# Row-tiled attention scores with keys of four heads, and compact softmax sums in every batch

### What is the reference?

```python
q = rope(layernorm(x) @ wq.T + bq)      # second attention: no biases
k = rope(ctx @ wk.T + bk)
v = ctx @ wv.T + bv
scores = einsum('bqhd,bkhd->bhqk', q, k) / sqrt(head_dim)
attn = softmax(scores, axis=-1)
x = x + einsum('bhqk,bkhd->bqhd', attn, v) @ wo.T + bo
```

### Which lines change?

- The score matmul contracts only the 32 or 64 feature rows of its four heads (a row tile of TensorE). The keys are written once for all batches, with each head at its place among four (`four_heads`, a new constant mask), instead of 512 wide once per batch. The rounded keys for the maxima stay as they were.
- From batch 1 on two scores are issued one after the other, then their two subtractions, then (in the first pair) the spread of the reciprocals of the batch before, then two products for the maxima.
- Compact sums, compact reciprocals and the spread are used in all batches of both attentions.
- VectorE scales the values of an earlier batch between the two halves of its maxima; ScalarE copies the spread behind the second exponential of a batch, not the first.
- In the opening of the first attention the maxima's products and the first scores come ahead of the transposes of batch 1's tokens, and ScalarE rounds batch 0's queries ahead of copying those tokens.

```diff
-        k_bd = sb("k_bd", [P, B, 512])
+        k_bd = sb("k_bd", [P, B, P])
...
+        def four_heads(engine, L):
+
+            o = k_bd[:, :, :].rearrange("p b (h k) -> p b h k", h=4)
+            return engine.tensor_tensor(o, k_rot[:, :, None, :].to_broadcast([P, B, 4, KV]),
+                                        k32(f"four{L.a}")[:, None, :, None].to_broadcast([P, B, 4, KV]), ALU.mult)
...
-            nc.tensor.matmul(score_bank[v % 2][:, :], k_bd[:, b, g * P:(g + 1) * P], q_t[b % 2][:, :],
+            rows_g = slice(g * L.cols, (g + 1) * L.cols)
+            nc.tensor.matmul(score_bank[v % 2][:, :], k_bd[rows_g, b, :], q_t[b % 2][rows_g, :],
                              start=True, stop=False)
...
-                if summing and few(L, b):
+                if summing:
...
-            pe_transpose_tokens(pe, n, 1, sum_bank)
             if L.a == 1:
+                pe_transpose_tokens(pe, n, 1, sum_bank)
                 keep_clock(KEEP_RAMP[0], TX)
             keys_ready(0)
             for i in range(L.hg):
                 pe_max_scores(pe, L, 0, i)
             for g in range(2):
                 pe_scores(pe, L, 0, g)
+            if L.a == 0:
+                pe_transpose_tokens(pe, n, 1, sum_bank)
...
                     for g in range(2, L.hg):
                         pe_scores(pe, L, 0, g)
+                    for g in range(2, L.hg):
                         pe_subtract_maxima(pe, L, 0, g)
...
-                    for g in range(L.hg):
-                        pe_scores(pe, L, b, g)
-                        pe_subtract_maxima(pe, L, b, g)
-                        if g == 0 and few(L, b - 1):
+                    for pair in range(0, L.hg, 2):
+                        for g in (pair, pair + 1):
+                            pe_scores(pe, L, b, g)
+                        for g in (pair, pair + 1):
+                            pe_subtract_maxima(pe, L, b, g)
+                        if pair == 0:
                             pe_spread(pe, L, b - 1)
                         if b + 1 < B:
-                            pe_max_scores(pe, L, b + 1, g)
+                            for g in (pair, pair + 1):
+                                pe_max_scores(pe, L, b + 1, g)
...
-            tokens(1)
-            rounded_q(0)
-            if L.a == 1:
+            if L.a == 0:
+                rounded_q(0)
+                tokens(1)
+            else:
+                tokens(1)
+                rounded_q(0)
                 act_rough(act, n, 2)
...
-                    if g == 0 and b >= 1 and few(L, b - 1):
+                    if g == 1 and b >= 1:
                         act_spread(act, L, b - 1)
...
                 for i in range(L.hg):
+                    if i == L.hg // 2 and b >= 2:
+                        scale(b - 2)
...
             for b in range(B):
-                if b >= 1 and few(L, b - 1):
-                    scale(b - 1)
                 if b + 1 < B:
                     maximum(b + 1)
+                else:
+                    scale(b - 1)
                 if 1 <= b < B - 1:
                     residual(b - 1)
                 if b + 2 < B:
                     query(b + 2)
-                if few(L, b):
-                    invert(b)
-                else:
-                    normalise(b)
+                invert(b)
...
             def keys(L):
                 pool.wait_ge(L.k_rot_ready, 1)
+                four_heads(P_, L).then_inc(L.k_bd_pool, 1)
                 for b in range(B):
-                    for dst in (k_bdr, k_bd):
-                        spread_keys(P_, L, b, dst).then_inc(L.k_bd_pool, 1)
+                    spread_keys(P_, L, b).then_inc(L.k_bd_pool, 1)
```

More of the change, by code:

```diff
@@ L56, in columns @@
     return out, at
-C32, C32_W = columns(ident=P, head0=16, head1=8, bv=P, ones=P, vmask0=P, vmask1=P, expert=P, crow=8)
+C32, C32_W = columns(ident=P, head0=16, head1=8, four0=4, four1=4, bv=P, ones=P, vmask0=P, vmask1=P, expert=P, crow=8)
 CSUM, CSUM_W = columns(sum0=P, sum1=2 * 32, spread0=4 * P, spread1=4 * P)
@@ L426, in dve_first_keys @@
             dve.wait_ge(L.k_rot_ready, 1)
-            spread_keys(nc.vector, L, 0, k_bdr).then_inc(L.k_bd_dve, 1)
+            spread_keys(nc.vector, L, 0).then_inc(L.k_bd_dve, 1)
         def dve_values(dve, L):
@@ L435, in dve_values, with spread_keys @@
             nc.vector.tensor_tensor(v_bd[:, :, :], vp, mask, ALU.mult).then_inc(L.v_bd_ready, 1)
-        def spread_keys(engine, L, b, dst):
-            o = dst[:, b, 0:L.heads * KV].rearrange("p (h k) -> p h k", h=L.heads)
+        def four_heads(engine, L):
+            o = k_bd[:, :, :].rearrange("p b (h k) -> p b h k", h=4)
+            return engine.tensor_tensor(o, k_rot[:, :, None, :].to_broadcast([P, B, 4, KV]),
+                                        k32(f"four{L.a}")[:, None, :, None].to_broadcast([P, B, 4, KV]), ALU.mult)
+        def spread_keys(engine, L, b):
+            o = k_bdr[:, b, 0:L.heads * KV].rearrange("p (h k) -> p h k", h=L.heads)
             return engine.tensor_tensor(o, k_rot[:, b:b + 1, :].to_broadcast([P, L.heads, KV]),
@@ L520, in pe_subtract_maxima @@
                              start=False, stop=True).then_inc(L.scores_ready, 1)
[L524 to L528, removed]
         def pe_spread(pe, L, b):
@@ L539, in act_spread @@
         def act_spread(act, L, b):
-            act.wait_ge(L.spread_psum, few_count(L, b))
+            act.wait_ge(L.spread_psum, b + 1)
             if b >= 1:
@@ L570, in pe_values @@
                     pe.wait_ge(L.probs_ready, L.hg * b + g + 1)
[L571 to L575, removed]
+                    last = nc.tensor.matmul(dst[g * L.cols:(g + 1) * L.cols, :], v_bd[:, b, g * L.cols:(g + 1) * L.cols],
+                                            probs[(L.hg * b + g) % 4][:, :], start=True, stop=True)
+                last.then_inc(L.ctx_ready, 1)
         def pe_project_out(pe, L, b):
@@ L596, in keys_ready @@
                 else:
-                    pe.wait_ge(L.k_bd_pool, 2 * b + 1 if L.a == 0 else 2 * (b + 1))
+                    pe.wait_ge(L.k_bd_pool, b + 1 if L.a == 0 else b + 2)
             pe_transpose_tokens(pe, n, 0, TX)
@@ L752, in maximum @@
                 nc.vector.tensor_tensor(lo, m_max[:, :, 0:L.heads], hi, ALU.subtract).then_inc(L.m_ready, 1)
[L754 to L761, removed]
             def invert(b):
@@ L768, in scale @@
             def scale(b):
-                dve.wait_ge(L.spread_ready, few_count(L, b))
+                dve.wait_ge(L.spread_ready, b + 1)
                 nc.vector.tensor_tensor(att_t[b % 2][:, :], (last_ctx if b == B - 1 else ctx_bank)[:, :], recip[:, :],
@@ L799, in dve_attention @@
                     query(b + 2)
-                if few(L, b):
-                    invert(b)
-                else:
-                    normalise(b)
+                invert(b)
             if L.a == 0:
-                dve.wait_ge(L.k_bd_pool, 2 * B - 1)
+                dve.wait_ge(L.k_bd_pool, B)
                 dve_rotate_keys(dve, chain, att[1])
@@ L905, in _ @@
             pool.wait_ge(att[0].k_rot_ready, 1)
-            spread_keys(P_, att[0], 0, k_bd).then_inc(att[0].k_bd_pool, 1)
+            four_heads(P_, att[0]).then_inc(att[0].k_bd_pool, 1)
             for b in range(1, B):
@@ L909, in _ @@
                     pool_normalise(pool, chain, x_in, 0, b)
-                for dst in (k_bdr, k_bd):
-                    spread_keys(P_, att[0], b, dst).then_inc(att[0].k_bd_pool, 1)
+                spread_keys(P_, att[0], b).then_inc(att[0].k_bd_pool, 1)
             pool.wait_ge(load["b_row"], 16)
@@ L1494, in _constants @@
         put(c32, C32, f"head{a}", p[:, None] // hd[a] == np.arange(HEADS[a])[None, :])
+        put(c32, C32, f"four{a}", (p[:, None] // hd[a]) % 4 == np.arange(4)[None, :])
         put(c32, C32, f"vmask{a}", (ke[None, :] // hd[a]) % 4 == p[:, None] // KV)
```

### Where does the old version spend its time?

The page is one execution under the profiler, slowest core; times in us unless marked ns, Lnnn a source line. Parts: engine busy times, 40 slices in busy tenths (PEclk is TensorE's granted clock), DMA queues, the critical chain, the costliest instruction groups (busy, mean ns, idle before and its releaser), DMA issues.

```text
span 231.9 us, 3239 instructions
## 1 busy us (share of the span) xinstructions
PE 176.3 (76%) x1165; PEld 113.6 (49%) x1172; DVE 137.1 (59%) x373; ACT 65.4 (28%) x151; POOL 100.5 (43%) x141
## 2 busy tenths in 40 slices
PE   5779899999988696876885598460058889999971
PEld 4753435353683584343364497350054445564661
DVE  0877799999462668878001030223669776866675
ACT  2311615344144043000041252240001342344340
POOL 3092899325056100000676657688004324074371
PEclk9997999999999889999799599796558999999998
DMA  6999999940103100000122112278650000000013
GB/s 169 399 372 427 406 406 300 295 127 4 47 0 93 11 4 0 3 0 0 35 52 60 36 33 58 33 207 215 194 179 0 0 1 3 0 0 3 0 45 137
DMA packets 19696, 25.25 MB, mean 109 GB/s; under 512 B 3937, under 2 KB 15841, under 8 KB 18913
## 3 DMA queue, kind: packets, MB, share of 16 engines
q1 hardware_dynamic: 17184, 22.09, 26.9%
q0 software_dynamic: 1920, 2.16, 5.0%
q10 hardware_dynamic: 576, 0.80, 1.1%
HBM read 17.65 MB, written 7.41 MB: 108 GB/s over the span
## 4 chain that ended last, share of the span: by engine, by line
PE 29%; issue 21%; POOL 18%; DVE 18%; DMA 8%; ACT 4%; DVEq 0%; ACTq 0%; POOLq 0%
POOL y L945 8%; PE bank L512 7%; POOL w L932 7%; PE bank L573 3%; DMA y<-xn_t,slot_token 3%; DVE stats L814 3%; DMA ctx_rows<-in_ctx 3%; PE bank L582 3%; PE bank L475 2%; DVE m_max L744 2%; PE bank L489 2%; PE bank L1297 2%; PE bank L535 2%; PE bank L447 2%; DMA x_add<-y 1%
## 5 line engine op out<-in xcount | busy, mean ns | idle before, releaser
L932 POOL DMA_INDIRECT w<-dispatch_rows,slot_token x16 | 15.5, 970 | 39.5 <-DVE slot_token L1220 34.9
L1226 DVE TENSOR_SCALAR xn_t<-bank,w 128x128 f32<-128x128 f32 x16 | 4.9, 346 | 39.1 <-remote 26.4
L512 PE MATMUL bank<-q_t,k_bd 128*128 128x512 f32 x48 | 26.1, 635 | 0.0
L945 POOL DMA_INDIRECT y<-xn_t,slot_token x16 | 21.3, 1329 | 9.5 <-DVE xn_t L1226 5.8
L1283 PE MATMUL bank<-zero 128*128 128x128 f32 x40 | 9.4, 428 | 19.3 <-DMA x_add<-y 16.4
L1410 PE MATMUL bank<-rows_t,w_up 128*128 128x256 f32 x48 | 14.8, 454 | 10.6 <-ACT rows_t L1053 5.5
L855 POOL TENSOR_SCALAR ln_v<-moments 128x4 f32<-128x4 f32 x10 | 2.0, 197 | 47.8 <-DVE moments L817 47.7
L1283 PEld LDWEIGHTS bank<-zero 128*128 128x128 f32 x40 | 8.9, 332 | 19.4 <-issue 16.6
L475 PE MATMUL bank<-xn_t,w_att 128*128 128x512 f32 x32 | 16.4, 623 | 1.7 <-ACT xn_t L667 1.5
L699 ACT ACTIVATE probs<-bank 128x512 f32<-128x512 f32 x24 | 14.0, 595 | 10.8 <-PE bank L519 9.0
L1053 ACT ACTIVATE rows_t<-bank 128x256 f32<-128x256 f32 x8 | 3.1, 384 | 47.5 <-PE bank L1400 33.3
(11 more groups left out here) (153 smaller groups left out, 373.8 us busy)
## 6 DMA issues: line engine op xcount, KB each, us to landing
y<-zero SPq DMA_DIRECT2D x4, 1024.0 KB, 17.6
w2t<-in_w2t SPq DMA_DIRECT2D x1, 2048.0 KB, 13.3
w<-in_w SPq DMA_DIRECT2D x1, 2048.0 KB, 17.7
w_down<-in_w_down SPq DMA_DIRECT2D x1, 1536.0 KB, 24.0
x_in<-in_x SPq DMA_DIRECT2D x4, 256.0 KB, 6.7
dispatch_rows<-xn SPq DMA_DIRECT2D x4, 256.0 KB, 2.4
x_in<-y SPq DMA_DIRECT2D x1, 1024.0 KB, 5.1
xn<-y SPq DMA_DIRECT2D x1, 1024.0 KB, 5.0
```

What stands on the lines that cost most here:

```text
L512: nc.tensor.matmul(score_bank[v % 2][:, :], k_bd[:, b, g * P:(g + 1) * P], q_t[b % 2][:, :], start=True, stop=False)
L932: P_.indirect_dma_start(rows[:, c, :], None, dispatch, bass.IndirectOffsetOnAxis(ap=slot_token[:, c:c + 1].bitcast(U32), axis=0)).then_inc ...
L945: P_.indirect_dma_start(y[e % Y_BUFFERS], bass.IndirectOffsetOnAxis(ap=slot_token[:, c:c + 1].bitcast(U32), axis=0), expert_out[:, e, h, : ...
```

### How fast was the old version?

| what | before |
|---|---|
| median of 3 runs | 233.81 us (233.56 to 242.03) |
| the profiled execution | 233.67 us, its span 231.9 us |
| TensorE matmul (PE) busy | 176.3 us, 76% of the span |
| VectorE (DVE) busy | 137.1 us, 59% |
| GpSimd (POOL) busy | 100.5 us, 43% |
| ScalarE (ACT) busy | 65.4 us, 28% |
| shares of the chain that ended last | PE 29%, issue 21%, POOL 18%, DVE 18%, DMA 8%, ACT 4% |
| score matmuls, line 512 | 26.1 us busy, 48 records, 635 ns each |

### What was predicted before the run?

The prediction took TensorE to bound most of the first attention and VectorE most of the second. Gains of 2.0 + 1.8 + 0.4 + 1.0 = 5.2 us gave 228.6 us, 8 times in 10 between 225.8 and 232.5 us.

### What happened to the run time?

The kernel now needs 1.7% less time.

Over 26 executions each the changed kernel has a median of 231.07 us (one of its executions took 861.14 us, which hardly moves a median) and the kernel before 233.56 us, 2.5 us more. The ratio is 0.9831, 95% interval 0.9791 to 0.9871. A second, later comparison of the same two kernels, over 6 and 11 executions, gave 228.31 us against 233.62 us, 5.3 us more, ratio 0.9755 (0.9704 to 0.9807).

The account below looks back on a forecast made before the run.

Parts of the forecast that it names:

- Batches 1 to 3: First attention, later batches: two score matmuls saved each, less the reciprocals' spread and split contexts and sums; 0.6 us net, three times 1.8 us.
- Second attention: Last batch saves one 0.86 us score matmul; scaling between maxima fills a wait, spread starts behind two scores; 1.0 us together.
- Opening: First attention's start: paired row tiles take half of 3.01 us, so maxima's transposes start near 20 us, not 22.16; 2.0 us won.
- batch 0's 0.4 us: First attention, batch 0: one score pair saved, partly hidden by other engines; 0.4 us, an estimate.
- VectorE "lies beside": First attention: VectorE's long reciprocals lie beside a path mostly through TensorE; removing them frees VectorE but shortens the end little.
- The rival: Row tiles do not overlap, or draw a lower clock: pairs save nothing, spreads cost 2.7 us, opening's order wins 0.7; near 236 us.

### Why was the prediction right?

The forecast was 5.2 us less, 228.6 us, ratio 0.978. Measured were 0.9831 and 0.9755, which is 229.9 and 228.1 us on the 233.81 us of the forecast; the medians were 231.07 and 228.31 us. All lie in the range of 225.8 to 232.5 us, and the direction was right. Of the two comparisons one came out slightly above the forecast time and one slightly below. That the total came so near is in part luck. The traces show 3.14 us of gain in the later batches of the first attention and in the second attention, where 2.8 us were forecast, out of parts that were each off; the 2.4 us forecast for the opening were a loss of 0.76 and 2.85 us in the two profiles of the changed kernel. What makes the median of the second comparison 5.3 us shorter than before, more than the 3.14 us, no trace shows.

**The main cause is the row-tiled scores that run in pairs.** With the scores contracted over all 128 rows again (and the keys written once per batch for that), and the new order, the compact sums and everything else kept, the kernel took 234.24 us, 1.0061 of the kernel before: no gain is left. The row tiles therefore carry the whole gain, and the rest of the change, without them, wins nothing. In the chain of waits two row tiles take 1.06 us together, and two full score matmuls 1.72 to 1.91 us. With the row tiles batches 1 to 3 of the first attention (from the transposes of batch 1's maxima to the copy of the router's logits) are 3.67 us shorter, or 3.05 us where the opening before them ran at full clock in both kernels, and the second attention 2.22 us. Row tiles without their issue in pairs were not tried. The Trainium skill, "TensorEngine Tiling (Array Packing)", Theoretical Speedup, gives a speedup of up to four times where the small dimension is at most 32, and up to two where it is at most 64. The trace agrees that tiles overlap; with two scores issued together both forms stay under a factor of two (1.91 to 1.06 us at most), and no run here tries four.

**Batches 1 to 3: right in the sum, by luck in its parts.** Forecast were 1.8 us, from two score matmuls saved in each batch (1.7 us) against the spread and the split of contexts and sums (1.1 us); the trace has 1.86 us (41.28 to 39.42 us). The saving was 3.05 to 3.67 us in the three batches and not 5.1 us. The compact sums, forecast to cost 3.3 us in them, won 1.24 us there: with the full sums put back alone these batches took 40.66 us. The three batches do not share the 1.86 us evenly, either: 1.0, 0.7 and 0.1 us.

**Second attention: right, slightly low.** Forecast 1.0 us, trace 1.28 us (40.30 to 39.02 us). Here too the parts were off: the forecast counted one score matmul of 0.86 us, and the row tiles were worth 2.22 us, of which the rest of the change took 0.94 us back (41.24 us with full-row scores, against 40.30 us before).

**Opening: the step that failed.** The forecast let the maxima's transposes start "when the maxima are there, near 20 us", and put 2.0 us, with batch 0's 0.4 us, on it. The maxima were there at 19.97 us, but TensorE came to them at 21.52 us: the pair had taken 2.01 us instead of 1.5 us, and the transposes of batch 1's tokens, which now stand between and were given no time, took 1.06 us. TensorE had stood still for 1.89 us ahead of the maxima's products, waiting for the rounded queries, and from 17.7 us it had half its clock until 24.5 us, where the kernel before had half its clock only from 18.2 to 21.6 us. Batch 1's maxima were transposed at 36.16 us in one profile and 34.07 us in another, later than the 33.31 us of before, instead of about 30.9 us. Six products of zeros in that wait held the clock at full: then TensorE came to batch 0's maxima at 20.23 us, 0.14 us after they were there, and to batch 1's at 31.64 us. So even at full clock the opening won 1.67 us and not 2.4 us. The forecast had taken half of 3.01 us, a duration mostly at half clock, as if the low stretch would be as short as before. The Trainium skill, "TensorE: Matmul & The Clock Gate", What's actually happening, says that the half rate is the default state which activity releases; the traces agree in so far as the filled wait was followed by full clock, and the empty one of 1.89 us by half.

How much of this reaches the time is open. In one profile each the kernel with the six products is 1.80 us ahead when the logits that follow the first attention are copied; by the times it is level (0.9765 against 0.9755). Which executions have the low stretch is seen only where a trace was kept. All four profiles of kernels with row tiles and no filling (the changed kernel twice, the old opening order, the full sums) have one of 6.8 us in the opening; with full rows and the new order the one profile taken had none. But that kernel also had its queries earlier: TensorE waited 1.03 us ahead of the maxima's products, against 1.24 to 1.89 us in the four and 1.30 us in the kernel before, with its low stretch of 3.4 us. Whether row tiles keep the clock low longer, or the waits do, or these profiles fell so by chance, was not separated. Nor does the new order alone explain it: with the old order in the opening, and all else changed, the low stretch was 6.8 us too.

**VectorE "lies beside": wrong for the changed kernel.** It was said that taking its long reciprocals away shortens the end little. With the full sums put back alone, VectorE's 3.35 us reciprocals stood in the chain of waits, it was busy for 21.58 of the 24 us from 36 to 60 us, and batches 1 to 3 took 1.24 us longer, although TensorE had three spreads less to do. The paired scores had made VectorE the next limit, and the compact sums belong with them. That is read from one profile: the time of that kernel, 0.9822 of before, does not differ from the change's.

**The rival fell in its first half.** That row tiles would not overlap, ending near 236 us, is refuted by the 1.06 us pair. Its second half, a lower clock, came, but in the opening and not in the batches, where the profiles of all kernels show full clock.

### What carries over to other kernels?

Where a contraction uses a part of the rows, issue two row tiles one right behind the other into two banks, as here, and look at once for the engine that sets the pace next. Do not price an opening or any stretch with waits in it by durations from a busy stretch: read the granted clock beside every duration, because a stretch in which TensorE waits can be followed by half the clock, as here from about 18 us on in the new order and in the old. Compare stages that repeat between profiles to hundredths of a microsecond, rather than spans that differ by themselves by two, and check that a stage does not depend on how the one before it ended.

### What did the runs show of the hardware?

- Executions of the same program differ with the granted clock over the whole span: the changed kernel took 226.59 us at a mean clock of 0.938 and 234.08 us at 0.891. Over 28 of its executions the correlation of the two is -0.87 (the one of 861.14 us, at a clock of 1.0, is left out).
- VectorE and GpSimd slowed each other, and the one that began later took longer. GpSimd's product over 128 x 512 values beside the addition that makes batch 0's queries: where GpSimd began first (14.09 against 14.19 us in the changed kernel), it took 1.04 us and VectorE's addition 1.49 us; where VectorE began first (14.01 against 14.22 us in the kernel with twelve products of zeros in TensorE's waits), the addition took 0.69 us and GpSimd 1.38 us.
- A row-tiled pair of 32 rows took 2.01 us at half clock and 1.06 us at full clock; in the second attention a pair of 64 rows took 1.06 us, also at full clock.
